# A graph network's counting sweep: a contraction cut into six pieces instead of three, its result copied one batch earlier

**Profiler page.** The page is one execution under the profiler, slowest core; times in us unless marked ns, Lnnn a source line. Parts: engine busy times, 40 slices in busy tenths (PEclk is TensorE's granted clock), DMA queues, the critical chain, the costliest instruction groups (busy, mean ns, idle before and its releaser), DMA issues. The chain is left out here.

```text
span 1843.1 us, 54389 instructions
## 1 busy us (share of the span) xinstructions
PE 1576.7 (86%) x22195; PEld 1457.8 (79%) x22195; DVE 1387.9 (75%) x2300; ACT 1268.5 (69%) x2036; POOL 801.2 (43%) x530
## 2 busy tenths in 40 slices
PE   5689999995599994888898888866997999999995
PEld 2689999995488773777787777756997899999995
DVE  7889999971578874999999999976886444444545
ACT  1456699974455545998998889855775666666665
POOL 1898554411045545889889888923000000000000
PEclk8899999996799996999999999978999999999998
DMA  1100000000212236011101100011000000000001
GB/s 67 48 9 11 9 11 9 9 4 10 63 42 67 71 86 116 8 47 42 47 8 43 47 28 26 7 39 41 30 15 2 22 21 1 4 4 1 18 1 57
DMA packets 65095, 54.85 MB, mean 30 GB/s; under 512 B 16089, under 2 KB 58810, under 8 KB 64754
## 3 DMA queue, kind: packets, MB, share of 16 engines
q1 hardware_dynamic: 61527, 48.87, 9.8%
q0 software_dynamic: 3328, 2.56, 0.7%
HBM read 39.58 MB, written 11.83 MB: 28 GB/s over the span
## 5 line engine op out<-in xcount | busy, mean ns | idle before, releaser
L2842 PE MATMUL sage_acc<-sage_cr,sage_hl 128*128 128x448 f32 x1750 | 375.9, 370 | 11.2 <-DVE sage_hl L2958 11.2
L2842 PEld LDWEIGHTS sage_acc<-sage_cr,sage_hl 128*128 128x128 f32 x1750 | 323.9, 189 | 35.2 <-DVE sage_hl L2958 11.3
L2656 PE MATMUL branch_acc<-z_room,branch_mask 128*128 128x102 bf16 (+1 forms) x5000 | 292.4, 212 | 58.8 <-DVE branch_mask L2585 42.9
L2868 ACT ACTIVATE sage_cr<-k_C 128x896 fp32r<-128x896 bf16 x250 | 235.2, 944 | 137.9 <-PE sage_acc L2842 132.7
L2591 DVE TENSOR_TENSOR branch_mask<-branch_mask,k_C 128x3126 bf16<-128x3126 bf16 x160 | 304.0, 1934 | 31.3 <-ACT branch_mask L2559 30.3
L2656 PEld LDWEIGHTS branch_acc<-z_room,branch_mask 128*128 128x128 bf16 (+1 forms) x5000 | 253.2, 99 | 81.5 <-DVE branch_mask L2585 46.4
L490 POOL DMA_INDIRECT z_room<-records,e_rows x100 | 217.7, 2177 | 152.9 <-PE swp_pT L608 87.1
L2928 DVE CAST sage_cr<-k_C 128x896 fp32r<-128x896 bf16 x250 | 127.9, 512 | 197.4 <-PE sage_acc L2842 197.4
L2559 ACT ACTIVATE branch_mask<-z_room 128x3126 bf16<-128x3126 f32 x80 | 225.0, 2889 | 29.3 <-PE branch_acc L2656 21.9
L2559 ACT ACTIVATE branch_mask<-branch_row,z_room 128x3126 bf16<-128x3126 f32 x80 | 225.3, 2890 | 26.0 <-PE branch_acc L2656 24.0
L2798 POOL TENSOR_TENSOR sage_xr<-sage_xr,sage_b 128x640 f32<-128x640 f32 x5 | 7.8, 1579 | 460.8 <-DMA sage_xr<-x 460.8
(11 more groups left out here) (340 smaller groups left out, 3076.5 us busy)
## 6 DMA issues: line engine op xcount, KB each, us to landing
l_v<-in_edge_attr SPq DMA_DIRECT2D x75, 96.0 KB, 1.9
z_room<-dst_row SPq DMA_DIRECT2D x12, 384.0 KB, 6.6
branch_row<-dst_row SPq DMA_DIRECT2D x12, 384.0 KB, 5.9
x<-l_x SPq DMA_DIRECT2D x10, 320.0 KB, 4.3
link<-table SPq DMA_DIRECT2D x8, 212.5 KB
z_room<-dst_row SPq DMA_DIRECT2D x4, 411.0 KB, 7.1
branch_row<-dst_row SPq DMA_DIRECT2D x4, 411.0 KB
z_room<-records,e_rows POOLq DMA_INDIRECT x100
```

Source lines behind the costliest of these rows:

```text
L2656: ins = pe.matmul(block_of(e, t)[0:wide.stop - wide.start], mask[:, slot(e, s), wide], v[:, s, 0:2, :, :].rearrange("p x r c -> p (x r c)" ...
L2842: ins = pe.matmul(acc[:, bank, 0:hi - lo], hl[:, part, g % RING, :], cr[:, n % CR_SLOTS, lo - first:hi - first], start=g == 0 and part == ...
L2868: nc.scalar.activation(cr[:, n % CR_SLOTS, 0:hi - lo], k.C[:, s, lo:hi], ACT.Copy).then_inc(raised_a, 1)
```

**Timings so far.**

- median of 3 runs: 1844.94 us (1840.26 to 1845.23)
- the profiled execution: 1844.94 us, span 1843.1 us
- TensorE clock granted, mean: 0.942 of full speed
- TensorE, VectorE, ScalarE, GpSimd busy over the span: 1576.7, 1387.9, 1268.5, 801.2 us
- from 56 to 410 us, about the sweep's share: TensorE, VectorE, ScalarE, GpSimd busy: 339.2, 323.4, 271.6, 208.9 us
- TensorE idle from 85 to 410 us, ended by VectorE's one-hots and by ScalarE's copies: 5.0 us in 4 waits, 4.0 us in 7 waits
- `finish_tile`'s copy: 25 times, 278 ns

**Reference program.**

```python
# 3125 nodes; dst sorted; x is 3125 x 128
neigh = segment_sum(h[edge_src] * edge_val[:, None], edge_dst)
x = (1.0 + eps) * h + neigh
x = relu(x @ W1 + b1)
x = x @ W2 + b2
x = layernorm(x_in + relu(x))
# the later layers need, for each pair (src, dst), how many edges join them
```

**Change tried.** The pieces of `contract(t - 1)` stood behind batches 2, 4 and 6 of tile t, with 8, 8 and 9 products (and the own term behind the last). They now stand behind batches 1 to 6, with 4 products each and 5 in the last. `finish_tile(t - 2)` waits for the end of the contraction that TensorE did in tile t - 1. VectorE builds the one-hots one batch ahead; before, this copy stood in its order between the one-hots of batches 1 and 2 of tile t, now it stands between those of batches 0 and 1. The third hunk only numbers the pieces for the new form.

```diff
         def contracted_in(t):
 
-            return (2, 4, 6) if t < TILES - 2 else (0,)
+            return range(1, 7) if t < TILES - 2 else range(1)
 
         def put_out(t, b):
 
-            if 1 < t < TILES - 1 and b == 1:
+            if 1 < t < TILES - 1 and b == 0:
                 return t - 2
             return t - 1 if t >= TILES - 2 and b == 3 else None
...
                 for t, b in order:
                     windows(t, b)
                     if t and b in contracted_in(t):
-                        contract(t - 1, contracted_in(t).index(b), len(contracted_in(t)))
+                        contract(t - 1, b - contracted_in(t)[0], len(contracted_in(t)))
                     if b == 3 and t + 1 < TILES:
                         turn(t + 1)
```

**Estimate beforehand.** The prediction took TensorE to bound the counting sweep: 0.33 us for piece changes and some 0.2 us of waiting make about 0.5 us a tile, over 15 tiles 7 us more. It forecast 1852 us, range 1843 to 1858.

**After the run.** New time over old: 1.0055, so slower.

With the change the kernel takes 1853.22 us (median, 1848.16 to 1855.11), against 1843.49 us in the same series: a ratio of 1.0055, 95% interval 1.0038 to 1.0072, or about 10 us slower. Two more series of the same two kernels gave ratios of 1.0006 (0.9987 to 1.0025) and 1.0048 (1.0032 to 1.0063). Both kernels differ from one execution to the next by some 7 us in this series, and by up to 21 us in a later one (the kernel before, 1840.38 to 1861.22); the traces show part of the reason.

What follows compares the result with a forecast made beforehand.

Steps and rivals of the forecast that it cites:

- That TensorE sets the pace: Counting sweep, where the change acts: TensorE is busy for all 14.00 us of a 14 us tile, VectorE for 13.21.
- The price of a piece: TensorE, window sums to contraction: each change of work costs about 0.11 us, three more a tile 0.33 us.
- The early copy: Behind the last piece: VectorE needs about 2.0 us, two batches cover 1.8, so TensorE waits some 0.2 us a tile.
- Nothing falls: Counting sweep: no saving seen; VectorE's waits on TensorE, 0.60 us, are those of an engine with slack.
- The sum: Counting sweep: about 0.5 us a tile over 22 tiles, 11 us; about 7 tiles free, leaving 15 x 0.5 = 7 us.
- The other side: Counting sweep: finer pieces even out supplies, TensorE's 9 us of waits shrink, for 1838 us; chance of faster 0.10.

**Why the prediction was right in its sum and wrong in parts.**

**Main cause.** The kernel is slower by 9.7 us (1843.49 to 1853.22, ratio 1.0055; 9.1 us and 1.0048 in a later series) because each steady tile of the counting sweep takes longer: 14.46 us in two traces and 14.76 in a third, against 14.02, 14.01 and 14.01 before. In the series whose two profiled executions lie 11.0 us apart (1839.09 and 1850.12), the sweep's last copy comes 10.4 us later, and twelve steady tiles alone hold 9.0 of it. In the series of the 9.7 us the profiled executions lie only 3.4 us apart, with 1.5 us of it in the sweep, so there the size is not shown by a trace. The 0.44 us a tile are two things: six pieces of contraction in place of three, which alone made the tile 14.15 us (+0.13), and VectorE's wait for the end of the contraction ahead of the early copy, 1.38 us, behind which TensorE waits for one-hots (+0.31).

**That TensorE sets the pace: right.** It was busy for all 14.00 us of a tile, and the stretches of its timeline account for each change of the tile: three batches of window sums in 3.06 us with the change and in 2.75 with the six pieces alone, against tiles of 14.46 and 14.15.

**The price of a piece: right in kind, too high.** The prediction took 0.11 us for each change between window sums and contraction and 0.33 a tile. With six pieces a piece of 8 passes took 0.98 us and one of 12 took 1.43, which leaves 0.08 for the change; with twelve pieces it was 0.08 again, and a tile took 14.59 us. The six pieces hold TensorE for 0.28 us more. Of that only 0.13 showed in the tile, since before the change TensorE already waited about 0.1 us once a tile for the one-hots of batch 2, hidden in a busy share of 14.00 of 14.00, and the new piece behind batch 1 took that wait away. The first weight load of a piece may be the cause of the price: an f32 load takes 192 ns and a bf16 load 117 in the traces; no run isolates it. "TensorE: Matmul & The Clock Gate" of the Trainium skill says, under its weight-path perf modes, that the fast weight load is used only for types other than FP32; the order of the two load times agrees.

**The early copy: the step was right, its size near by luck.** The prediction counted one wait of TensorE of 0.2 us. The trace marks one of 0.23 us, and the tile grew by 0.31: the stretch of three batches around the wait took 3.06 us with it and 2.75 without. One term of that step, 0.15 us for VectorE to see the contraction's end, was an estimate from no row; after the change the copy began 0.20 us behind the end (216.50 to 216.70). But with the early copy alone, three pieces as before, the tile took 14.88 us, +0.86, and the kernel 1.0049 times before's: there the one-hots of batch 2 come late as well. The two parts of the change do not add up (0.13 + 0.86 is 0.99, together they cost 0.44), because the piece behind batch 1 covers the second wait. With five pieces behind batches 1 to 5, so that the copy in the same early place found its contraction done, a tile took 14.17 us in the first half of the sweep and the kernel 0.999 times before's (0.9975 to 1.0006). So what costs is VectorE standing still for the contraction, not where the copy stands; in the second half, at 14.54 us a tile, the copy did not wait either, and TensorE waited for ScalarE.

**Nothing falls: wrong.** The prediction saw no saving and let the early tiles only hide some of the loss. Before the change, between one and three of the first tiles took 15.9 to 17.4 us in each trace, since VectorE waited for a tile's records. In the first trace before, from 85 to 149 us, it waited 8.4 us in all, 4 times, at most 2.7 us:

```profile
DVE swp_key L535 <- DMA z_room<-records,e_rows: 8.4, 4, 2.7
```

After the change they take 14.46 or 14.84. That gave back 5.7 us in the first pair of traces, where three tiles had been late, but 1.7 us of it went again in the interval ahead of them, which takes 15.6 to 15.8 us in all three traces after and 14.05 to 14.79 before. In the change it is the early copy that does it: with the six pieces alone two tiles of 16.43 and 16.81 us remained. The prediction also called VectorE's waits on TensorE, 0.60 us ahead of the one-hots of batch 2, those of an engine with slack. They were not all slack: these one-hots, begun at 219.34 us and done at 221.00, are those that TensorE waited 0.1 us for.

**The sum: right in total, wrong in its parts.** 15 tiles at 0.5 us were to make 7 us (7.5, to be exact). The traces have 0.44 us on tiles that were not late, the early tiles winning, and nothing lost in the four ScalarE-bound tiles of the faster rhythm (14.60 to 14.51 each, as forecast; 14.81 in the slower one). By that alone the loss would be 1.3 to 2.7 us in the traces of the faster rhythm (14.46 us a tile), and one series gave a ratio of 1.0006. What can make up the rest of the 9.7 us is what the prediction did not have: the slower rhythm of 14.76 us, seen in one of three traces, and executions of before whose early tiles are less late (one late tile, last copy at 422.76 us and not 426.71). That the executions of 1852 to 1855 us in the first series were in the slower rhythm fits its size, but only their times are known, not their traces. So the total came out near by luck: terms that were too high stood in for two effects that were not foreseen.

**The other side** was that finer pieces would spare TensorE's 9 us of marked waits. They did shrink, to 3.3 us (1.3 for one-hots, 2.0 for ScalarE, from 85 to 420 us in the first trace), and it did not help: they sat in the late early tiles and the ScalarE-bound ones, while unmarked time was added to every steady tile.

**What to carry to other kernels.**

Before moving a consumer's wait earlier in its engine's program, count the batches that its customer can still work on once the wait ends, for the next item and for the one after it: here three batches of 0.92 us covered a copy and a batch of one-hots of 1.57 us all but 0.1 us, two did not. An engine shown as busy all the time may hide a wait of 0.1 us a tile; compare the length of equal stretches with and without neighbours that feed it. And when two parts of a change share one buffer of slack, measure each alone: 0.13 and 0.86 us made 0.44.

**What the runs showed of the hardware.**

A gather issued by GpSimd did not get on while VectorE built one-hots without a break. GpSimd's timeline, in the first trace before and in the first after:

```profile
211.63 4.22 POOL L490 DMA_INDIRECT z_room<-records,e_rows  x1 [5.81 <-PE swp_pT L608]
216.16 0.90 POOL L490 DMA_INDIRECT z_room<-records,e_rows  x1 [0.30 <-issue]
```

```profile
206.05 10.05 POOL L490 DMA_INDIRECT z_room<-records,e_rows  x1 [0.30 <-issue]
216.40 0.91 POOL L490 DMA_INDIRECT z_room<-records,e_rows  x1 [0.30 <-issue]
```

The shortest gathers take 0.90 us. The long ones ended at 215.85 and 216.10 us; VectorE's pauses began at 215.07 and 215.33 us (the ends of the one-hots ahead of them, 214.30 + 0.77 and 214.55 + 0.78). They lie 0.78 and 0.77 us behind the pause's begin, and so do 38 of the 43 gathers of these two traces that last over 3 us, whether they are held for 4, 10 or 19 us. Of the other five, all but one in the early tiles, three ended 0.78 us behind one-hots that VectorE's copy of `pV` followed at once, and not a pause. One of these three, in the first trace before:

```profile
104.58 12.00 POOL L490 DMA_INDIRECT z_room<-records,e_rows  x1 [0.30 <-issue]
115.03 0.77 DVE L395 TENSOR_TENSOR z_room<-z_room,swp_weights 128x1200 bf16<-128x1200 bf16 x1
115.72 0.28 DVE L549 COPY l_v<-swp_pV 128x128 f32<-128x128 f32 x1
116.05 0.37 DVE L390 TENSOR_TENSOR z_room<-e_keys,swp_tab 128x400 bf16<-128x400 bf16 x1
```

The one-hots end at 115.80 us, the gather at 116.58, again 0.78 us later, with VectorE's copy in between. So it is the end of the chain of one-hots that lets a gather on, and the copy is no part of that chain. Of the last two, one ended at a pause of 0.07 us and one shows no pause at all. "SBUF — State Buffer" of the Trainium skill states a rule that fits, in its section on the two separate sides: a VectorE operation with two inputs in SBUF and a GpSimd operation that reads SBUF exclude each other for a whole instruction. The operations that build the one-hots have two such inputs, the copy from PSUM has none, and the gather takes its row numbers from SBUF. The traces agree in when the hold ends; they do not show the port, and here it lasted over many VectorE instructions and not one.

So the breaks in VectorE's chain are what feeds the gathers, and this is, by the runs, why a change that made VectorE wait 1.38 us a tile took the lateness out of three early tiles: with that wait put into tiles 2 to 6 alone they took 14.9 us each and none was late. The early copy is not the only way to it: with twelve pieces and the copy where it was, VectorE waited for TensorE 11 times in the first four intervals, and none was late. It can also turn against the kernel. Where VectorE's pause ahead of the copy was 0.95 us, the records came 0.56 us after VectorE asked for them, so VectorE reached the next copy later and paused less there. Both rhythms, 14.46 and 14.76 us, lasted for the whole sweep in their traces; what starts the one or the other stays open.
